# Adjacency attention on one core: the order of small work around factored scores, and the place of three factor loads

**Profile.** How to read it: one execution, slowest core, us unless ns; L and a number is a source line. 1 busy time by engine, 2 the same in 40 slices (tenths; PEclk the granted TensorE clock), 3 DMA queues, 4 the chain that set the end, 5 groups by cost and what they waited for, 6 DMA issues and landing times.

```text
span 1591.2 us, 23808 instructions
## 1 busy us (share of the span) xinstructions
PE 1527.3 (96%) x6998; PEld 690.2 (43%) x6998; DVE 1136.1 (71%) x2295; ACT 650.4 (41%) x1080; POOL 217.2 (14%) x291
## 2 busy tenths in 40 slices
PE   8998999977989999999999999999999999999998
PEld 5543444433434444444444444444444444444444
DVE  5889777746867668686766867677676867667672
ACT  5776344423343334333343433333343433434342
POOL 5163000010010010102011010101001010200100
PEclk9999999988999999999999999999999999999999
DMA  9834777767776888878778887778888787778854
GB/s 346 267 75 113 188 193 183 185 156 164 180 199 155 232 225 197 211 182 208 187 195 214 211 220 173 209 182 197 208 198 227 185 200 180 199 202 198 225 133 106
DMA packets 470020, 306.50 MB, mean 193 GB/s; under 512 B 378307, under 2 KB 390851, under 8 KB 469830
## 3 DMA queue, kind: packets, MB, share of 16 engines
q1 hardware_dynamic: 469952, 305.74, 76.1%
q10 hardware_dynamic: 6, 0.01, 0.0%
HBM read 194.78 MB, written 19.40 MB: 135 GB/s over the span
## 4 chain that ended last, share of the span: by engine, by line
PE 56%; issue 14%; DVE 13%; ACT 6%; DMA 6%; SPq 3%; POOL 2%; DVEq 0%; ACTq 0%; POOLq 0%
PE R L874 9%; PE R L875 9%; PE R L876 9%; PE S L874 7%; PE S L875 6%; PE S L876 6%; DMA Kbuf<-key_factors 3%; PE M L874 3%; PE M L875 3%; PE M L876 3%; DVE Zbuf L1660 2%; ACT drop L1338 2%; ACT Zbuf L1344 1%; SPq L601 1%; DVE Zbuf L1716 1%
## 5 line engine op out<-in xcount | busy, mean ns | idle before, releaser
L1338 ACT ACTIVATE drop<-Zbuf 128x512 f32<-128x512 f32 x256 | 160.8, 628 | 606.5 <-DVE cmx L1660 348.9
L874 PE MATMUL R<-Vbuf,pT 128*128 128x512 f16 x1008 | 383.2, 380 | 5.8 <-DMA pT<-ph 2.3
L875 PE MATMUL R<-Vbuf,pT 128*128 128x512 f16 x1008 | 383.0, 380 | 0.0
L876 PE MATMUL R<-Vbuf,pT 128*128 128x512 f16 x1008 | 382.8, 380 | 0.0
L874 PE MATMUL S<-Kbuf,qT 128*128 128x512 f16 x628 | 239.2, 381 | 24.4 <-DMA Kbuf<-key_factors 18.5
L876 PE MATMUL S<-Kbuf,qT 128*128 128x512 f16 x628 | 239.0, 381 | 0.0
L875 PE MATMUL S<-Kbuf,qT 128*128 128x512 f16 x628 | 239.0, 381 | 0.0
L1660 DVE CUSTOM_DVE_ANT_0 Zbuf<-drop,Zbuf 128x512 f32<-128x512 f32 x256 | 183.7, 718 | 0.0
L1768 DVE TENSOR_SCALAR drop<-drop,common 128x512 f32<-128x512 f32 x232 | 136.4, 588 | 64.7 <-ACT drop L1338 62.5
L1716 DVE SCALAR_TENSOR_TENSOR Zbuf<-S,rs,adjb 128x512 f32<-128x512 f32 x145 | 108.5, 749 | 76.8 <-PE S L876 62.6
L874 PEld LDWEIGHTS R<-Vbuf,pT 128*128 128x128 f16 x1008 | 98.9, 98 | 129.6 <-DMA pT<-ph 5.4
(11 more groups left out here) (277 smaller groups left out, 2042.3 us busy)
## 6 DMA issues: line engine op xcount, KB each, us to landing
Kbuf<-key_factors SPq DMA_DIRECT2D x171, 512.0 KB, 4.8
adjb<-in_adj_dram SPq DMA_DIRECT2D x256, 256.0 KB, 3.3
xq<-in_x_dram SPq DMA_DIRECT2D x32, 256.0 KB, 2.8
Kbuf<-in_L_gnn_key_dram SPq DMA_DIRECT2D x8, 1024.0 KB, 13.7
xr<-in_x_dram SPq DMA_DIRECT2D x32, 256.0 KB, 2.8
out_dram<-xr SPq DMA_DIRECT2D x31, 256.0 KB, 2.7
Vbuf<-in_L_gnn_value_dram SPq DMA_DIRECT2D x7, 1024.0 KB, 7.7
key_factors<-early SPq DMA_DIRECT2D x48, 128.0 KB, 2.5
```

The lines of the kernel that those rows point to most:

```text
L874: nc.tensor.matmul(ps, lhs[0], rhs[0], start=start, stop=False, skip_group_check=added)
L875: nc.tensor.matmul(ps, lhs[0], rhs[1], start=False, stop=False, skip_group_check=added)
L876: return nc.tensor.matmul(ps, lhs[1], rhs[0], start=False, stop=stop, skip_group_check=added)
L1338: nc.scalar.activation(drop[:, :], tile_of(s.i, s.j), ACT.Abs).then_inc(abs_ready, 1)
```

**Timings so far.**

| what | before |
|---|---|
| time, median of 3 | 1593.28 us (1589.53 to 1594.22) |
| profiled execution, its own time / span | 1592.98 / 1591.2 us |
| TensorE busy | 1527.3 us (96%) |
| VectorE / ScalarE / GpSimd busy | 1136.1 (71%) / 650.4 (41%) / 217.2 us (14%) |
| DMA, mean over the span | 193 GB/s |
| the load of a key factor, x171, 512 KB | median 4.8 us from issue to landing |
| TensorE busy of 100 us, 300 to 400 us | 79.39 us, granted clock 0.90 |
| TensorE busy of 100 us, 700 to 800 us | 98.66 us, granted clock 1.00 |
| from one matmul to the next in the chain, full clock | 0.22 us |

**Computes.**

```python
h = relu(layernorm(x))                      # x: 4096 x 512
q, k, v = h @ Wq.T + bq, key @ Wk.T + bk, value @ Wv.T + bv
s = (q @ k.T) / 64                          # 4096 x 4096
s = s * adj                                 # adj: zeros and ones
s = where(abs(s) < 1e-5, -1e9, s)
out = x + (softmax(s) @ v) @ Wm.T + bm
```

**Patch.**

`early` marks steps 2 to 7 of a factored pass (j = 2 to 7). In these, the row sums and the output row of an earlier tile (j = 3) and the exponentials (j = 2, 4, 6) go ahead of the step's scores on VectorE and ScalarE. The split of the query tile at j = 0 and its DMA turn go to the front of the step on all three engines. The second half of the mixed sums is split behind the scores of its step. The three first factor loads, at the ends of steps 49 and 50, are issued together at the start of step 49.

```diff
+                self.q_first = self.strassen and j == 0 and self.halves_q is not None
 # SyncE (turn_q holds what stood in the place below)
+                if isinstance(s.t, int) and s.i == TWO_FROM and s.j == 1:
+                    sp.wait_ge(x_step, chain_before(16))
+                    sp.wait_ge(scores_done, s.t - 1)
+                    for what, q in (((0, "B11"), 4), ((0, "B21"), 5), ((1, "B11"), 6)):
+                        load_factor(what, q)
                 starts = STARTS_THREE if s.three else STARTS_TWO
...
+                if s.q_first:
+                    turn_q(s, rows)
...
-                if s.halves_q is not None:
-                    wait(sp, q_split, s.halves_q - 1)
-                    sp.sem_inc(split_seen, 1)
-                    wait(sp, scores_done, NC * (s.halves_q - 2))
-                    sp.sem_inc(slot_seen, 1)
-                    sp.dma_start_transpose(qT[:, 1 - s.p, :, :, :].rearrange("p h s n -> p (h s) n"), rows).then_inc(q_in, 16)
-                    if s.more_x:
-                        sp.dma_start(xq[:, :], x[bass.ds(s.halves_q * P, P), :]).then_inc(x_in, 16)
+                if s.halves_q is not None and not s.q_first:
+                    turn_q(s, rows)
...
-                if isinstance(s.t, int) and s.t in (49, 50):
-                    if s.t == 49:
-                        sp.wait_ge(x_step, chain_before(16))
-                        sp.wait_ge(scores_done, 47)
-                    for what, q in ([((0, "B11"), 4), ((0, "B21"), 5)], [((1, "B11"), 6)])[s.t - 49]:
-                        load_factor(what, q)
 # ScalarE, in step(s)
+                if s.q_first:
+                    query_high(s)
...
                 if s.strassen and s.j == 2:
                     act.wait_ge(x_step, chain_before(16))
                     wait(act, scores_done, PASS * s.i)
-                    for k in range(2):
-                        wait(act, s_made, 2 * s.nth + k + 1)
-                        nc.scalar.activation(qS[:, 0, 4 * k:4 * k + 4, :].rearrange("p s n -> p (s n)"), mixes[:, k * CW:(k + 1) * CW], ACT.Copy)\
-                            .then_inc(s_hi, 1)
+                    high_of_mixes(s, 0)
+                if s.early and s.c == 3 and s.has_out:
+                    out_high(s)
+                if s.early and s.c % 2 == 0:
+                    weights_of(s)
                 if s.has_scores:
                     wait(act, z1_ready, s.t + 1)
                     wait(act, cmax_ready, s.t)
                     nc.scalar.activation(drop[:, :], tile_of(s.i, s.j), ACT.Abs).then_inc(abs_ready, 1)
-                if s.c % 2 == 0 and s.has_exp:
...
+                if s.strassen and s.j == 2:
+                    high_of_mixes(s, 1)
+                if s.c % 2 == 0 and s.has_exp and not s.early:
+                    weights_of(s)
...
+                if s.c == 3 and s.has_out and not last_out(s) and not s.early:
+                    out_high(s)
+                if s.halves_q is not None and not s.q_first:
+                    query_high(s)
 # VectorE, in step(s)
+                if s.q_first:
+                    query_low(s)
                 if s.strassen and s.j == 3:
-                    for k in range(2):
-                        low_of_mixes(s, k)
+                    low_of_mixes(s, 0)
                 if s.unit == 1:
...
                 if s.early:
                     probs_low(s)
                     tile_max(s)
+                    if s.c == 3 and s.has_out:
+                        out_low(s)
                 if s.has_scores:
...
+                if s.strassen and s.j == 3:
+                    low_of_mixes(s, 1)
...
+                if s.c == 3 and s.has_out and not s.early:
+                    out_low(s)
...
+                if s.halves_q is not None and not s.q_first:
+                    query_low(s)
```

More of the change, by code:

```diff
@@ L589, in turn_out, with turn_q @@
                 sp.dma_start_transpose(ho[:, :, :, :].rearrange("p h s n -> p (h s) n"), rows).then_inc(o_in, 16)
+            def turn_q(s, rows):
+                wait(sp, q_split, s.halves_q - 1)
+                sp.sem_inc(split_seen, 1)
+                wait(sp, scores_done, NC * (s.halves_q - 2))
+                sp.sem_inc(slot_seen, 1)
+                sp.dma_start_transpose(qT[:, 1 - s.p, :, :, :].rearrange("p h s n -> p (h s) n"), rows).then_inc(q_in, 16)
+                if s.more_x:
+                    sp.dma_start(xq[:, :], x[bass.ds(s.halves_q * P, P), :]).then_inc(x_in, 16)
             def load_probs(s):
@@ L1292, in value_high, with high_of_mixes, weights_of, query_high @@
                     nc.scalar.activation(v_pair(j, 0), v_stage(j), ACT.Copy, scale=v_scale).then_inc(v_hi, 1)
+            def high_of_mixes(s, k):
+                wait(act, s_made, 2 * s.nth + k + 1)
+                nc.scalar.activation(qS[:, 0, 4 * k:4 * k + 4, :].rearrange("p s n -> p (s n)"), mixes[:, k * CW:(k + 1) * CW], ACT.Copy)\
+                    .then_inc(s_hi, 1)
+            def weights_of(s):
+                k, pp = probs_group_at(s.i, s.j - NC) // 2, 1 - s.p
+                if s.c == 0:
+                    wait(act, smax_ready, s.b)
+                at = Zbuf[:, pp, 2 * k * CW:2 * (k + 1) * CW]
+                nc.scalar.activation(at, at, ACT.Exp, bias=smx[:, pp, NC + 1:NC + 2], scale=unit_of(s.t, s.b - 1, pp, k),
+                                     accum_out=psums[:, pp, k:k + 1]).then_inc(exp_done, 1)
+            def query_high(s):
+                if isinstance(s.t, int) and s.halves_q <= OWN:
+                    act.wait_ge(q_scaled, s.halves_q)
+                else:
+                    wait(act, q_small, q_read(s.halves_q))
+                wait(act, h_in, 16 * (s.halves_q - 1))
+                nc.scalar.activation(row[:, 0, :], xq[:, :], ACT.Copy).then_inc(q_hi, 1)
+            def out_high(s):
+                wait(act, rsum_ready, 3 * (s.b - 1))
+                wait(act, pv_done, NC * (s.b - 1))
+                wait(act, q_in, 16 * (s.b + 1) if s.has_next else 16 * (NB - 1))
+                nc.scalar.activation(row[:, 0, :], O[s.p][:, :], ACT.Copy, scale=rsum[:, 2:3]).then_inc(o_hi, 1)
             def step(s):
+                if s.q_first:
+                    query_high(s)
                 if s.unit == 0:
@@ L1642, in low_of_mixes, with query_low, out_low @@
                 nc.vector.tensor_tensor(low, mixes[:, k * CW:(k + 1) * CW], high, ALU.subtract).then_inc(s_ready, 1)
+            def query_low(s):
+                wait(dve, q_hi, s.halves_q)
+                nc.vector.tensor_tensor(row[:, 1, :], xq[:, :], row[:, 0, :], ALU.subtract).then_inc(q_split, 1)
+            def out_low(s):
+                o, q = s.b - 2, s.p
+                wait(dve, exp_done, NPAIR * (o + 1))
+                nc.vector.tensor_reduce(rsum[:, 0:1], psums[:, q, :], X, ALU.add).then_inc(rsum_ready, 1)
+                wait(dve, rsum_ready, 3 * o + 1)
+                nc.vector.tensor_scalar(rsum[:, 1:2], rsum[:, 0:1], PSCALE, None, ALU.mult).then_inc(rsum_ready, 1)
+                wait(dve, rsum_ready, 3 * o + 2)
+                nc.vector.reciprocal(rsum[:, 2:3], rsum[:, 1:2]).then_inc(rsum_ready, 1)
+                if last_out(s):
+                    dve.wait_ge(rsum_ready, 3 * NB)
+                    dve.wait_ge(pv_done, STEPS)
+                    for h in range(2):
+                        nc.vector.tensor_scalar(xq[:, h * 256:(h + 1) * 256], O[q][:, h * 256:(h + 1) * 256], rsum[:, 2:3], None,
+                                                ALU.mult).then_inc(last_row, 1)
+                    for h in range(2):
+                        dve.wait_ge(last_hi, h + 1)
+                        nc.vector.tensor_tensor(ho[:, 1, 2 * h:2 * h + 2, :].rearrange("p s n -> p (s n)"), (M0, W[0])[h][:, 0:256],
+                                                ho[:, 0, 2 * h:2 * h + 2, :].rearrange("p s n -> p (s n)"), ALU.subtract)\
+                            .then_inc(last_lo, 1)
+                else:
+                    wait(dve, o_hi, o + 1)
+                    nc.vector.scalar_tensor_tensor(out=row[:, 1, :], in0=O[q][:, :], scalar=rsum[:, 2:3], in1=row[:, 0, :],
+                                                   op0=ALU.mult, op1=ALU.subtract).then_inc(o_split, 1)
             def probs_low(s):
@@ L1832, in step @@
                     row_units(s.scaled, 1 - s.p, 0, NPAIR, 2 * (s.scaled - 2))
-                if s.halves_q is not None:
-                    wait(dve, q_hi, s.halves_q)
-                    nc.vector.tensor_tensor(row[:, 1, :], xq[:, :], row[:, 0, :], ALU.subtract).then_inc(q_split, 1)
+                if s.halves_q is not None and not s.q_first:
+                    query_low(s)
                 if s.c == 6 and s.has_out:
```

**Predicted.** TensorE was taken to set the end, busy for 1527.3 of 1591.2 us, so only its idle and slow time could be won. 1593.3 - 13 + 1 - 2 makes about 1579 us, range 1570 to 1588.

**After the run.** Change in run time: -1.5%.

| | before | after |
|---|---|---|
| median of 4 runs | 1593.75 us (1589.53 to 1597.18) | 1570.58 us (1565.95 to 1570.83) |
| ratio, 95% interval | | 0.9849 (0.9819 to 0.9879) |
| span of the profiled execution | 1591.2 us | 1568.8 us |
| VectorE busy | 1136.1 us | 1147.4 us |
| GpSimd busy | 217.2 us | 226.1 us |

The account below looks back on a forecast made before the run.

Parts of the forecast that it names:

- the first gap: TensorE's 9.93 us idle before step 50 in pass 3: loads issued near 338 to 339 take off 4 to 5 us.
- The opening: Start of pass 3's factored scores: 12 to 14 us won, entered as 13, with 1 us given back.
- the gap before step 51: TensorE's 7.56 us idle until a factor lands: 7 us go, as the factor is there when wanted.
- the half-rate matmuls: Eight to twelve matmuls behind a gap, 0.43 against 0.22 us each: without the second gap about 1.7 us come back.
- The later passes: 700 to 1500 us: exponentials ahead of scores free ScalarE's copy and bring left sums sooner, 2 us over the whole kernel.
- the discount: Later passes' 6.0 and 2.3 us of waits counted as only 2, since a third of a microsecond lost per pass undoes it.
- The way to slower: Output row and exponential delay the score tile 2 us in 13 factored passes: 26 less 13 gives 1606 us; slower 0.05.
- VectorE's part: At the first gap in pass 3, VectorE's own chain may take 1 to 2 us of the gain.

**Why the prediction was right in direction and short in size.**

The main cause of the measured outcome is the first factor loads: issued together at the start of step 49, with nothing else changed, they took the kernel from 1590.89 to 1578.17 us (ratio 0.9915, interval 0.9899 to 0.9932; the whole change has 0.9849), and by the traces they are 14 of a lead of 24 us. Lead means how much sooner the n-th matmul starts than in the kernel before, counted from matmul 1480, just ahead of the first gap. The second cause is the new place of step 2's exponential, about 8 us, which the prediction had sized at 2. The exponential alone brings nothing; it needs another part of the change, by all that was read the second mixed sum behind the scores.

**The opening was forecast at 12 us (13 less 1) and gave 15.9.** The opening is the stretch up to 408 us of the kernel before, where pass 3 starts its factored scores and TensorE stood 9.93 us before step 50 and 7.56 us before step 51. The mechanism named held: the loads had been issued late in SyncE's order and not because their data was late; the gap before step 51 vanished; the half-rate matmuls behind it went too. The first gap shrank by 5.8 us where 4 to 5 were named. With the query's turn put back the same gap is 6.96 in place of 4.11 us, so about 2 us of the opening come from the turn. With these steps 16.0 us were won by matmul 1544, 370 us in the kernel before.

Two things were not foreseen, and that they cancel is luck. A new gap of 2.78 us appeared a step later, at another factor; with the half-rate matmuls behind it, it took 4.2 us. In the chain of waits this factor's load starts when the store of a factor to HBM has landed. And a stop of 2.83 us at 391 us before, with the matmuls at 0.43 us each behind it, shrank to 0.48 us and left no slow matmuls; this gave 4.0 us back.

The prediction took 335.99 us for the end of the last subtraction that the loads need. That is the end of the second of three; the third ended at 336.71 us, as VectorE's timeline of before shows:

```profile
335.28 1.43 DVE L1635 TENSOR_TENSOR R<-R,Kbuf 128x512 f32<-128x512 f32 x2
```

The forecast that the first load would be issued near 338 to 339 held all the same: it was 338.91.

**The later passes were forecast at 2 us for the whole kernel and gave about 8.** This is the step that failed: the mis-sized term is "2 us over the whole kernel". From matmul 1700 to 6570 (408 to 1495 us before) the lead grows by 8.1 us, 7.7 of them in nine passes. There are three reasons.

First, the discount was too heavy. The prediction read 8.3 us of waits in 800 us and gave 2, since a third of a microsecond lost elsewhere in a pass would undo the gain. Over the 13 factored passes that would be 4.3 us. Such a loss did come: over nine passes, counted from start to start of the matmuls, 3.9 us more were spent at waits for factor loads, 0.4 us a pass. But 11.4 us were won at the copies and sums. (With the loads alone, which change nothing in these passes, the waits for factor loads read 1.8 us more than before, so the 3.9 are known to about 2.)

Second, the totals of the view of waits, 6.0 and 2.3 us, are less than what the stops cost. In one pass of before:

```profile
1031.40 0.38 PE L876 MATMUL R<-Vbuf,pT 128*128 128x512 f16 x1
1032.47 0.38 PE L874 MATMUL S<-Kbuf 128*128 128x512 f16 x1 [0.69 <-DVE Zbuf L1695]
```

The two starts are 1.07 us apart, where matmuls that aren't held stand 0.22 apart: the stop cost 0.85 us, and the view lists 0.69, from the end of the modelled record of 0.38. Each stop costs 0.16 us more than listed, and the shortest aren't listed at all: at step 3's copy no wait stands in the nine passes, where by starts 2.3 us were lost. By starts the copies and sums cost 15.6 us in the nine passes of before (827 us), and 4.2 after.

Third, the chain behind these stops was not followed. The chain of waits before, 1018 to 1033 us, goes back from the stop for the sums of step 4 to the second mixed sum on GpSimd (L819):

```profile
1020.89 1.18 POOL Zbuf L819
...
1022.63 0.48 ACT drop L1338
...
1024.29 0.18 ACT Zbuf L1344
...
1024.85 0.62 ACT ph L1311
...
1029.37 0.70 ACT row L1364
...
1031.54 0.70 DVE Zbuf L1695
...
1032.47 0.38 PE S L874
```

Absolute value (drop), exponential (L1344), the split of the weights (ph) and the output row (row) stand in it one behind another. ScalarE in the same steps, before:

```profile
1019.83 0.63 ACT L1333 ACTIVATE Kbuf<-Zbuf 128x512 f16<-128x512 f32 x1 [0.72 <-POOL Zbuf L816]
1022.09 0.63 ACT L1333 ACTIVATE Kbuf<-Zbuf 128x512 f16<-128x512 f32 x1 [1.64 <-POOL Zbuf L819]
1022.63 0.61 ACT L1338 ACTIVATE drop<-Zbuf 128x512 f32<-128x512 f32 x1
1023.15 1.23 ACT L1344 ACTIVATE Zbuf<-Zbuf,smx,common 128x1024 f32<-128x1024 f32 x1
...
1024.38 0.57 ACT L1298 ACTIVATE Zbuf<-S 128x512 f32<-128x512 f32 x1
```

and after:

```profile
1000.73 0.62 ACT L1302 ACTIVATE Kbuf<-Zbuf 128x512 f16<-128x512 f32 x1
1001.25 1.23 ACT L1310 ACTIVATE Zbuf<-Zbuf,smx,common 128x1024 f32<-128x1024 f32 x1
...
1003.91 0.63 ACT L1374 ACTIVATE drop<-Zbuf 128x512 f32<-128x512 f32 x1 [1.33 <-DVE Zbuf L1772]
1004.45 0.61 ACT L1302 ACTIVATE Kbuf<-Zbuf 128x512 f16<-128x512 f32 x1
1004.97 0.58 ACT L1333 ACTIVATE Zbuf<-S 128x512 f32<-128x512 f32 x1
```

Before, ScalarE waits 0.72 and 1.64 us for two mixed sums on GpSimd, and then does absolute value, exponential and copy (L1298) without a pause. After, the first sum is there in time, the exponential fills the time until the score tile (L1374 still idles 1.33 us), and the second sum goes behind it. The copy releases TensorE in step 3, and the weights' split behind it feeds VectorE's chain to the sums of step 4. So step 2's exponential stood ahead of both waits, where the prediction named it for the copy and didn't say what makes the left sums come sooner.

The exponential is needed and isn't enough. With the three exponentials alone moved in the kernel before, the kernel took 1592.89 us against 1592.38 (ratio 1.0003, interval 0.9993 to 1.0013). With them alone put back in the changed kernel it took 1578.69 us (ratio 0.9915, interval 0.9896 to 0.9933, where the whole change has 0.9849, 0.9819 to 0.9879), and the lead of the nine passes went from 7.7 to -0.8 us. With step 2's alone put back it took 1576.94 us (ratio 0.9912, interval 0.9896 to 0.9929), with a lead of 0.5 us there: it is this one.

That the second mixed sum behind the scores is the partner is read from the chain and ScalarE's rows, and left over when the other parts are taken away; it wasn't tried by itself. The loads alone won nothing in these passes. With the query's turn put back, and the first sum so 0.73 us late for ScalarE again, the stops at step 3's copy and at the sums of step 4 stayed away; 4.2 of the 7.7 us stayed, and what was lost was lost at factor loads. With the output row put back 2.2 us of the stop at the sums of step 4 came back, and the kernel was no slower.

**The way to slower** was that the output row and exponential ahead of the scores hold the score tile back by 2 us a pass. For the exponential it didn't come, since ScalarE idled ahead of the tile; but the exponentials alone did delay step 2's absolute value by 1.1 us. Of the output row neither harm nor gain is seen in the time: put back behind the scores on both engines, the kernel took 1567.82 us (ratio to before 0.9853, against 0.9849 with it ahead).

**VectorE's part.** The prediction kept 1 us for a delay of VectorE's own chain, and it was real. The last piece's subtractions start the loads; with the turn ahead, GpSimd starts on the mixed sums at the same moment. VectorE before:

```profile
334.56 0.69 DVE L1635 TENSOR_TENSOR R<-Kbuf 128x512 f32<-128x512 f16 x1
```

and VectorE and GpSimd after:

```profile
335.76 1.65 DVE L1660 TENSOR_TENSOR R<-Kbuf 128x512 f32<-128x512 f16 x1
```

```profile
335.57 1.29 POOL L814 TENSOR_TENSOR Zbuf<-qT 128x512 f32<-128x512 f16 x1 [15.20 <-DMA qT<-row]
```

The same instruction took 1.65 us in place of 0.69, ending 0.55 us after GpSimd's, and it stands in the chain to the first load. In the kernel before GpSimd started on the mixed sums only at 340.77 us. The Trainium skill (SBUF — State Buffer, "Who interferes with whom") says that a VectorE instruction with two SBUF inputs contends with a GpSimd instruction that reads SBUF. The trace agrees: this one reads two tiles of Kbuf, and took 0.96 us longer; the next ones, with one input in PSUM, took 0.71 us.

**What to carry to other kernels.**

Where an engine is 96% busy, measure each stop from start to start of its instructions and not by the listed idle time, and compare two kernels by the start of the same n-th instruction; that gives the gain of each stretch and leaves start-up differences out. Compare it with a kernel that was not changed in that stretch: here one read 1.1 and -0.9 us where nothing had been touched. Before sizing a reordering, follow an in-order engine's queue back from the instruction that releases the bound engine: what stands ahead of it, and what that waits for. A move may be worth nothing until the wait in front of it is moved too. And look at what else the bound engine waits for afterwards: here part of what was won at the copies and sums (3.9 of 11.4 us in nine passes) was lost at the factor loads.

**What the runs showed of the hardware.**

- VectorE and GpSimd working at the same time: 1.65 us for a VectorE subtraction with two SBUF inputs that took 0.69 us before. VectorE's busy time grew by 11.3 us in all, with the same number of instructions (1136.1 to 1147.4 us); with the query's turn put back, so that the mixed sums start later, it was 1138.7 us.
- Behind a stop of 9.93 us TensorE ran at 0.43 us a matmul for twelve matmuls, with a granted clock of 0.50 (the lower of its two levels, 1.2 GHz; 349.2 to 353.9 us), and then at 0.22 us a matmul with a granted clock of 1.00 (2.4 GHz). Over 345 to 360 us the granted clock was 0.69 before and 0.90 after, where the stop was 4.11 us and about eight matmuls were slow.
- Each stop of TensorE cost 0.16 us more than the idle time listed ahead of it (0.85 against 0.69 us), as a matmul's record of 0.38 us is longer than the 0.22 us from one start to the next.
